# Merged blocks and a new order of a recurrent layer's work in a vision tower on eight cores

### What is the reference?

```python
def time_mix(x, v_first, p, is_first_layer):
    xx = token_shift(x) - x
    xr = x + xx * p['x_r']      # and xw, xk, xv, xa, xg in the same way
    r = xr @ p['W_r']
    w = -jax.nn.softplus(-(p['w0'] + jnp.tanh(xw @ p['w1']) @ p['w2'])) - 0.5
    k = xk @ p['W_k']
    v = xv @ p['W_v']
    if is_first_layer: v_first = v
    else: v = v + (v_first - v) * jax.nn.sigmoid(p['v0'] + xv @ p['v1'] @ p['v2'])
    a = jax.nn.sigmoid(p['a0'] + xa @ p['a1'] @ p['a2'])
    g = jax.nn.sigmoid(xg @ p['g1']) @ p['g2']
    kk = (k * p['k_k']).reshape(B, T, H, N)
    kk = kk / jnp.maximum(jnp.linalg.norm(kk, axis=-1, keepdims=True), 1e-12)
    k = k * (1.0 + (a - 1.0) * p['k_a'])
    decay = jnp.exp(-jnp.exp(w)).reshape(B, T, H, N)
    y = wkv7(rh, decay, kh, vh, -kk, kk * ah).reshape(B, T, C)
    y = group_norm_heads(y, p['ln_x_w'], p['ln_x_b'], H)
    bonus = jnp.sum(rh * kh * p['r_k'], -1, keepdims=True) * vh
    return ((y + bonus.reshape(B, T, C)) * g @ p['W_o'], v_first)
def encoder_forward(x, params):
    for i in range(6):
        att, v_first = time_mix(layer_norm(x, ln1_w, ln1_b), v_first, p, i == 0)
        x = x + att
        x = x + channel_mix(layer_norm(x, ln2_w, ln2_b), p)
```

### What was edited?

The first three stages share one block, as do the first norm and the layers. Within a layer, the norms write scaled tokens with a border column of minus the bias, the shift is taken from them, and ScalarE adds the bias. The values are centred per head by a matrix product before the recurrence uses them, so the group norm has no mean of its own. The gate's products, the bonus sums and their copies go behind the recurrence; the keys, the copies and `v_difference` get new places or engines; the first layer leaves out the step of v.

```diff
-        with ExitStack() as ctx:        # tok, relu and ffn: a block and a barrier each
+        with ExitStack() as ctx:
+            tok_sm, tok_used, tok = tok_stage(ctx, pool)
+            relu_sm, relu_used, relu = relu_stage(ctx, pool[len(tok_used):], tok_sm["h_out"])
+            ffn_sm, ffn_used, ffn = ffn_stage(ctx, pool[len(tok_used) + len(relu_used):], relu_sm["h_new"])
+            with nc.Block() as block:
...
 def norm_features
-  dve.scalar_tensor_tensor(scaled[:, m], xc[:, m], w[:, m:m + 1], rstd[:, 0], ALU.mult, ALU.mult)
-  dve.tensor_scalar(tokens[:, m], by_image(scaled[:, m]), b[:, m:m + 1], None, ALU.add)
-  dve.tensor_tensor(by_image(xx[:, m]), xn[:, m, :, 0:T], tokens[:, m], ALU.subtract)
+  dve.scalar_tensor_tensor(out[:, m, :, 1:], by_image(xc[:, m]), w[:, m:m + 1], by_image(rstd[:, 0]), ALU.mult, ALU.mult)
...
 gpsimd, in a layer
+  gps.tensor_scalar(normed1[:, :, :, 0], spread(ve("ln1_b"), 2, NB), -1.0, None, ALU.mult)
-  gps.tensor_scalar(gain[:, m], tha[:, m], derived[:, 3, m:m + 1], derived[:, 4, m:m + 1], ALU.mult, ALU.add)
+  gps.tensor_tensor(vd[:, :], vf[:, :], v[:, :], ALU.subtract)
-  gps.tensor_scalar(gain_gate[:, m], gate[:, m], vl("ln_x_w")[:, m:m + 1], None, ALU.mult)
-  gps.tensor_scalar(vstep[:, :], vd[:, :], we("first")[:, 0:1], None, ALU.mult)
-  gps.tensor_tensor(vf[:, :], vf[:, :], vstep[:, :], ALU.subtract)
...
 tensor, in a layer
-  pe.wait_ge(*at("kf_ready", 1))
-  keep_clock(pe, 1, 2)
-  pe.wait_ge(*at("b_ready", 3))
+  pe.wait_ge(*at("b_ready", 2))         # ahead of the turned products
+  widen([both(V2_BANK)[:, m] for m in range(2)], we("v2"), low_v)      # from the front to here
+  pe.wait_ge(*at("b_ready", 3))         # ahead of the gram products
...
   fourth(0)
   fourth(1)
+  for m in range(2):
+    last = pe.matmul(both(V_CENTRED)[:, m], const("centre"), v[:, m], start=True, stop=True)
+  last.then_inc(sm["v_centred"], 1)
   rest(0)
...
-  head_sums(const("heads"), rkr, RKR_SUMS, "rkr_ready", "rkr_sums")
+  pe.matmul(LOW_G, we("g1")[:, 0], mixed["x_g"][:, :], start=True, stop=False)      # from the front
+  pe.matmul(LOW_G, we("g1")[:, 1], mixed["x_v x_g"][:, :], start=False, stop=True)
...                                      # behind u_made
-  keep_clock(pe, 2, 1, 256)
+  widen([both(G2_BANK)[:, m] for m in range(2)], we("g2"), low_g)      # from the front
...                                      # behind y_made
-  head_sums(const("headavg"), y, GN_MEAN, "y_ready", "gn_mean")
-  keep_clock(pe, 5, 3)
-  head_sums(const("headavg"), sq, GN_VAR, "gn_squared", "gn_var")
+  head_sums(const("heads"), rkr, [both(RKR_SUMS)[:, m] for m in range(2)], "rkr_ready", "rkr_sums")
+  pe.wait_ge(*at("y_ready", 2))
+  keep_clock(pe, 5, 1)
+  head_sums(const("headavg"), sq, [bank_of(n) for n in GN_VAR], "gn_squared", "gn_var")
...
 vector, in a layer
+  dve.tensor_tensor(by_image(xx[:, m]), normed1[:, m, :, 0:T], normed1[:, m, :, 1:], ALU.subtract)
-  dve.tensor_copy(low_wa[64:128], LOW_WA[64:128])
-  dve.tensor_copy(low_v[:, :], LOW_V)
   kb, bk with kk_a, (before: k_final, bk with k_final), ar, (after: k_final, floor, bk with k_final), reciprocal
-  dve.tensor_tensor(vd[:, :], vf[:, :], v[:, :], ALU.subtract)
-  dve.tensor_tensor(xc[:, m], y[:, m], bank_of(GN_MEAN[m]), ALU.subtract)
-  dve.tensor_tensor(xg_c[:, m], xc[:, m], gain_gate[:, m], ALU.mult)
+  dve.tensor_tensor(xg_c[:, m], y[:, m], gain_gate[:, m], ALU.mult)
   bonus and bonus_gated: from between the far steps and U to behind xg_c
...
 scalar, in a layer
+  act.activation(by_image(tokens[:, m]), normed1[:, m, :, 1:], ACT.Identity, bias=ve("ln1_b")[:, m:m + 1])
+  act.activation(low_wa[64:128], LOW_WA[64:128], ACT.Copy)
-  kk[0], kk[1], tanh_w[0], tanh_w[1], tanh_a x2, r, grow, shrink, low_g x2, v, tanh_v x2, gate, table load, rkr x2
+  kk[0], tanh_w[0], tanh_w[1], kk[1], tanh_a x2, gain x2, grow, shrink, r, low_v, v, tanh_v x2
   power2, v_tokens
+  act.activation(v_own[:, :], both(V_CENTRED), ACT.Copy)
   nv, far1
+  low_g x2, table load, rkr x2, gate, gain_gate x2
-  act.activation(sq[:, m], xc[:, m], ACT.Square)
+  act.activation(sq[:, m], y[:, m], ACT.Square)
...
   roots of n2
+  act.activation(by_image(tokens[:, m]), normed2[:, m, :, 1:], ACT.Identity, scale=derived[:, 5, m:m + 1], bias=vl("ln2_b")[:, m:m + 1])
```

More of the change, by code:

```diff
@@ L428, in build, with gpsimd, sync @@
-            nc.all_engine_barrier(sems_to_clear=used)
+            def gpsimd(gps):
+                gps.memset(zeros[:, :], 0.0).then_inc(sm["zeros"], 1)
+            def sync(sp):
+                for j in range(0, 6, 2):
+                    sp.dma_start(patches[:, j:j + 2], dram["patches"][:, j:j + 2]).then_inc(loaded[f"embed{j // 2}"], 16)
+                    c = slice(PADM * j, PADM * (j + 2) if j < 4 else width(TOK_FIELDS[:3]))
+                    sp.dma_start(wt[:, c], dram["tok"][:, c]).then_inc(loaded[f"embed{j // 2}"], 16)
+                first = width(CONST_FIELDS[:4])
+                sp.dma_start(consts[:, 0:first], dram["consts"][:, 0:first]).then_inc(loaded["consts"], 16)
+                cut = [width(TOK_FIELDS[:n]) for n in (3, 4, 5, 8)]
+                for i, n in enumerate(["attn", "values", "mlp"]):
+                    sp.dma_start(wt[:, cut[i]:cut[i + 1]], dram["tok"][:, cut[i]:cut[i + 1]]).then_inc(loaded[n], 16)
+                sp.dma_start(cls[:, :], dram["cls"][:, :]).then_inc(loaded["cls"], 16)
+                sp.dma_start(consts[:, first:], dram["consts"][:, first:]).then_inc(loaded["masks"], 16)
+                sp.dma_start(relu_weights[:, :], dram["relu"][:, :]).then_inc(loaded["relu"], 16)
+                sp.dma_start(own[:, :], dram["ffn_own"][:, :]).then_inc(loaded["ffn"], 16)
+                sp.dma_start(ffn_weights[:, :], dram["ffn"][:, :]).then_inc(loaded["ffn"], 16)
+                sp.dma_start(early[:, :], dram["early"][0]).then_inc(loaded["early"], 16)
+                sp.dma_start(moe_weights[:, :], dram["moe"][:, :]).then_inc(loaded["moe"], 16)
@@ L576, in build, with sync, tensor, make_scores @@
-            nc.all_engine_barrier(sems_to_clear=used)
+            def sync(sp):
+                sp.wait_ge(entered, S)
+                sp.dma_start(experts[:, :, :], dram["experts"].rearrange("e p n -> p e n")).then_inc(loaded["experts"], 16)
+            def tensor(pe):
+                pe.wait_ge(entered, S)
+                norm_tensor(pe, sm, "n1", stream(H), stream(sq), stat)
+                pe.wait_ge(loaded["relu"], 16)
+                for s in range(S):
+                    pe.wait_ge(sm["n1_scaled"], s + 1)
+                    for m in range(6):
+                        if s:
+                            pe.wait_ge(sm["q_copied" if m < 3 else "k_copied"], m % 3 + 1)
+                        project(pe, [psum[:, m, 0:C]], w("w_qk")[:, :, 128 * m:128 * m + 128], xn[:, :, s]).then_inc(sm["qk_made"], 1)
+                pe.wait_ge(sm["n1_rstd"], S)
+                for n in range(S * NB):
+                    if n >= 2:
+                        pe.wait_ge(sm["v_copied"], n - 1)
+                    s, c = n // NB, n % NB * T
+                    out = psum[0:T, 6 + n % 2, 0:D]
+                    pe.matmul(out, xn[:, 0, s, c:c + T], w("w_v")[:, 0], start=True, stop=False)
+                    pe.matmul(out, xn[:, 1, s, c:c + T], w("w_v")[:, 1], start=False, stop=True).then_inc(sm["v_made"], 1)
+                def make_scores(n):
+                    if n == 0:
+                        pe.wait_ge(sm["q_copied"], 3 * S)
+                        pe.wait_ge(sm["k_copied"], 3 * S)
+                        pe.wait_ge(sm["v_copied"], S * NB)
+                    if n >= 2:
+                        pe.wait_ge(sm["h_new"], n - 1)
+                    s, c = n // NB, n % NB * T
+                    for a in range(4):
+                        r = 32 * a
+                        for g in range(3):
+                            last = pe.matmul(scores(n)[:, a, T * g:T * g + T], k[r:r + 32, g, s, c:c + T], q[r:r + 32, g, s, c:c + T],
+                                             start=True, stop=True, tile_position=(r, 0))
+                        if a % 2:
+                            last.then_inc(sm["scores_made"], 1)
+                def turn(n):
+                    pe.wait_ge(sm["o_copied"], n + 1)
+                    bank = 4 * (n % 2) + 1
+                    pe.transpose(psum[:, bank, 256:256 + T], o[0:T, n % 2, 0:128], ident[0:T, 0:T])
+                    pe.transpose(psum[0:64, bank, 384:384 + T], o[0:T, n % 2, 128:D], ident[0:T, 0:T]).then_inc(sm["turned"], 1)
+                make_scores(0)
+                keep_clock(pe, 5, 2)
+                for n in range(S * NB):
+                    if n:
+                        turn(n - 1)
+                    for a in range(4):
+                        if a % 2 == 0:
+                            pe.wait_ge(sm["att_ready"], 2 * n + a // 2 + 1)
+                        for h in range(a, NH, 4):
```

(98 more changed lines are left out.)

1190 lines of the change are left out of this document (533 added, 657 removed).

### What did one profiled run look like?

How to read it: one execution, slowest core, us unless ns; L and a number is a source line. 1 busy time by engine, 2 the same in 40 slices (tenths; PEclk the granted TensorE clock), 3 DMA queues, 4 the chain that set the end, 5 groups by cost and what they waited for, 6 DMA issues and landing times. The chain is left out here.

```text
span 398.0 us, 8938 instructions; the slowest of 8 cores (392.1 to 398.0 us)
## 1 busy us (share of the span) xinstructions
PE 363.0 (91%) x3582; PEld 281.9 (71%) x3582; DVE 193.3 (49%) x663; ACT 159.2 (40%) x436; POOL 71.2 (18%) x118
## 2 busy tenths in 40 slices
PE   6898798888888999999999999999999999998995
PEld 3666575566764886788678767787778677866895
DVE  2151132261012874387438724874487438743641
ACT  1535312222643632363236322652265226422750
POOL 0000005800003420041004100330033004200340
PEclk9999998966998999999999989999999999999999
DMA  7999795000001340224022401340135023000000
GB/s 195 332 311 329 273 283 199 0 2 0 2 0 43 145 180 4 65 122 181 4 72 114 180 4 29 159 159 25 46 140 177 8 59 127 2 2 0 2 2 14
DMA packets 5769, 39.72 MB, mean 100 GB/s; under 512 B 736, under 2 KB 1376, under 8 KB 3680
## 3 DMA queue, kind: packets, MB, share of 16 engines
q1 hardware_dynamic: 5728, 39.15, 28.7%
HBM read 39.02 MB, written 0.13 MB: 98 GB/s over the span
## 5 line engine op out<-in xcount | busy, mean ns | idle before, releaser
L91 PE MATMUL psum<-zeros 128*128 128x512 bf16 (+1 forms) x388 | 106.8, 395 | 2.6 <-POOL zeros L219 1.3
L91 PEld LDWEIGHTS psum<-zeros 128*128 128x128 bf16 x388 | 38.7, 102 | 31.7 <-issue 8.1
L1085 POOL TENSOR_TENSOR squared<-kk 128x260 f32<-128x260 f32 x6 | 3.7, 619 | 118.7 <-ACT kk L1449 118.7
L1043 ACT ACTIVATE squared<-centred 128x130 f32<-128x130 f32 x24 | 6.1, 303 | 41.8 <-DVE centred L1028 41.8
L1509 ACT ACTIVATE mix_rectified<-psum 128x130 f32<-128x130 f32 x36 | 9.0, 280 | 21.2 <-PE psum L1289 21.2
L1294 PE MATMUL psum<-mix_hidden,late_weights 128*128 128x130 f32 x144 | 17.1, 275 | 0.0
L1294 PEld LDWEIGHTS psum<-mix_hidden,late_weights 128*128 128x128 f32 x144 | 16.6, 191 | 0.0
L1499 ACT ACTIVATE squared<-centred 128x130 f32<-128x130 f32 x12 | 3.4, 312 | 29.2 <-DVE centred L1412 29.2
L1285 PE MATMUL psum<-xx,late_weights 128*128 128x130 f32 x72 | 11.6, 284 | 3.5 <-DVE xx L1428 3.5
L1432 DVE TENSOR_TENSOR mix_hidden<-mix_rectified 128x130 f32<-128x130 f32 x36 | 9.3, 295 | 11.0 <-ACT mix_rectified L1509 11.0
L148 ACT ACT_TABLE_LOAD x7 | 9.0, 1283 | 13.3 <-PEq L428 4.6
(11 more groups left out here) (414 smaller groups left out, 927.4 us busy)
## 6 DMA issues: line engine op xcount, KB each, us to landing
late_weights<-late_dram SPq DMA_DIRECT2D x6, 1797.0 KB, 8.2
early_weights<-early_dram SPq DMA_DIRECT2D x6, 1744.5 KB, 8.4
tok_weights_then_experts<-experts_dram SPq DMA_DIRECT2D x1, 5388.0 KB, 20.9
ffn_weights<-ffn_dram SPq DMA_DIRECT2D x1, 2757.0 KB, 31.2
tok_weights_then_experts<-tok_dram SPq DMA_DIRECT2D x1, 2304.0 KB, 20.3
tok_weights_then_experts<-tok_dram SPq DMA_DIRECT2D x1, 1536.0 KB, 11.1
relu_weights<-relu_dram SPq DMA_DIRECT2D x1, 1059.0 KB, 23.7
moe_weights<-moe_dram SPq DMA_DIRECT2D x1, 931.0 KB, 38.1
```

The costliest lines, as they stand in the source:

```text
L91: pe.matmul(psum[:, bank, 0:columns], zeros[:, 0:128], zeros[:, 0:columns], start=True, stop=True)
L1043: act.activation(sq[:, m], xc[:, m], ACT.Square).then_inc(sm[p + "_squared"], 1)
```

### How long did it take before?

| | |
|---|---|
| median of 3 runs | 403.09 us (402.31 to 430.65) |
| the profiled execution | 399.8 us, span of its slowest core 398.0 us |
| PE busy | 363.0 us (91%), of it 106.8 us matmuls on zeros |
| DVE busy | 193.3 us (49%) |
| ACT busy | 159.2 us (40%) |
| POOL busy | 71.2 us (18%) |
| mean granted TensorE clock | 0.963 to 0.987 over the cores |

### Did it help?

Run time went down by 3.8%.

The changed kernel takes 386.94 us (median of 4 runs, 386.11 to 387.51) beside 402.7 us for the kernel before on the same chip: 0.9621 of its time, with a 95% interval of 0.959 to 0.9652. The profiled execution took 387.51 us.

What follows compares the result with a forecast made beforehand. The dependent chain, not TensorE's own work, was taken to set the time. Some 2.5 us a layer, 15 us in six layers, plus some 3 us for borders and table loads made 18 us off 403.09 us: 385 us, range 379 to 393.

Steps and rivals of the forecast that it cites:

- A layer is one dependent chain: Layer across TensorE, VectorE and ScalarE: the chain sets its 40 us, though TensorE is called busy for 38.73 us.
- The bias of both norms: Two norms per layer: ScalarE adds the bias beside VectorE, taking out about 0.48 us each, 0.9 us per layer.
- The group mean and the bonus leave the way from y to the squares: Group norm: mean, subtraction and bonus leave, saving about 0.9 us; centring v ahead of the near inverse takes back about 0.4.
- The subtraction of v goes to GpSimd: In each layer: the subtraction of v goes to GpSimd, saving 0.39 us.
- The gate's work and its table load: ScalarE before y: gate work and table load move into its idle time and are expected done in time.
- An earlier tanh: Ahead of the decay scan: half the 0.63 us pair of scaled keys no longer precedes the tanh, saving 0.3 us.
- other keys and copies: In each layer: later keys and copies give perhaps 0.4 us more, by estimate.
- Three borders less: Block borders: three go, 0.8 us each, with the table loads some 3 us in all.
- The strongest way to the other side: Six layers: shorter fillers drop TensorE's clock, late gates behind; 12 us and more lost, 398 us; within 2% got 0.08.

### Why was the prediction right, and where its steps were not?

The forecast was 385 us within 379 to 393 us; the kernel took 386.94 us. The main cause is a shorter dependent chain in each of six layers: 37.63 us instead of 39.4 to 39.5 us. Its largest part is the new order of keys and copies ahead of the recurrence, and half of that is that VectorE's first products of the keys no longer run beside GpSimd's: one of them, ar, took 0.96 us and takes 0.42 us. From the doubled x, the input of the first layer, to the last layer's last addition the least time of a core went from 237.4 to 225.9 us, 11.5 of the 15.8 us between the medians. What the single parts are worth, each put back alone into the changed kernel: the old order of keys and copies 1.3 us a layer at full clock, and all of the gain (405.99 us) with the lowered clock that it brings; the norms' bias on VectorE 0.83 us (392.05 us); the gate and bonus sums ahead of the recurrence 0.42 us (391.31 us); the group norm's own mean 0.14 us (389.1 us). They add up to 2.7 us and not to 1.8 us, so they aren't independent. That a step taken from one engine is worth more once the others have caught up would fit, but it was not tried.

- *A layer is one dependent chain, and TensorE's share of busy time says nothing against it.* Held. VectorE's busy time fell by 11% and TensorE stayed busy, 91% before and 92% after, while the layer got 1.8 us shorter.
- *The bias of both norms, 0.9 us a layer.* Held: with the bias back on VectorE a layer took 0.83 us more. In the traces the two norms show 0.40 and 0.29 us, since ScalarE's bias operation on the second norm is not done in time and VectorE waits 0.43 us for it.
- *The group mean and the bonus leave the way from y to the squares, 0.9 us, and centring v takes back 0.4 us.* The first part measured 0.83 us. The second was mis-sized: the centring product holds TensorE for 0.64 us right ahead of the near inverse, and with it taken out VectorE's wait there fell by 0.77 us. Exchanging the two centrings alone is worth 0.14 us a layer and not the 0.5 us that the two terms make.
- *The subtraction of v goes to GpSimd, 0.39 us.* Right in size, but hidden behind the centring product. From the near matrices to their fourth powers VectorE took 4.23 us before, 4.57 us after, and 3.80 us with the centring product taken out.
- *The gate's work and its table load find idle time on ScalarE and are done in time.* Half right. VectorE didn't wait for its copies, but its second product stands in TensorE's queue between U and the last outputs that make y, 0.64 us where a filler of 0.21 us stood, and y comes 0.44 us later after U. This term was missing. It cost less than leaving the gate in front, where its copies and its table load of 1.28 us on ScalarE make VectorE start the step behind the squares 0.80 us later.
- *An earlier tanh 0.3 us, other keys and copies perhaps 0.4 us.* The step that failed most: the order of the front is worth 1.3 us a layer and was the largest part. The forecast counted links and kept their lengths. But in the old order VectorE's product ar (the keys times the decay factor that the code calls shrink) ran beside GpSimd's products and took 0.96 us, and it takes 0.42 us in the new one. With the old order and the lowered clock filled away a layer took 38.95 us; with GpSimd also held back until VectorE had made its three products, these took 0.42 us each and a layer 38.28 us. The Trainium skill, in "SBUF — State Buffer", section "Who interferes with whom", states that a VectorE instruction with two SBUF inputs contends with a GpSimd instruction that reads SBUF. The trace of the changed kernel agrees: beside a GpSimd product VectorE's k_final, with one input in PSUM, kept 0.42 us, and bk, with both in SBUF, took 0.65 us where it takes 0.42 us alone.
- *Three borders less, 3 us.* Somewhat too high. The wait that the term was taken from did shrink: at the first front border the first subtraction of a norm waits 0.81 us instead of 1.68 us, at the second 0.81 or 1.3 us by core instead of 1.54 us or more; at the border that is left it waits 2.05 instead of 1.71 us. On cores with as much lowered clock in the front stages, the stretch from the first stage's end to the doubled x took 1.8 to 2.2 us less without the two front borders (75.7 against 73.7 to 73.9 us), and the border ahead of the layers adds 0.25 us. With the borders put back the kernel took 390.12 us, with an interval that overlaps. In the two profiled executions less shows, 75.7 against 75.2 us on the best cores, since on those the granted clock in the second stage was 1.00 before and 0.91 after. GpSimd's first work of the third stage now runs beside that stage, but other cores with the same front kept 1.00 there, so what lowers the clock stays open.
- *The strongest way to the other side, a clock lowered in every layer.* It did not come in this kernel, whose layers all ran at full clock in the trace, but it was the right rival. With the gate behind the recurrence and the keys in the old order TensorE waited 1.93 us for ar in a layer read, its clock fell to the lower level for 6 us behind that wait, 26 of the 40 layers timed on its eight cores were longer by 1.4 us or more, and the kernel took 405.99 us. Eight fillers in that wait brought 393.89 us and no lowered clock in a layer. So the moved gate needs either the new order or such fillers.

That the total came out within 2 us is in part luck. Per layer the forecast was 2.5 us and the chain got 1.8 to 1.9 us shorter: the front was undersized by up to 0.6 us, but the two products in TensorE's way cost 0.8 us more than was allowed for them, and by the put-back runs the parts are worth less together than alone. Six layers and the three borders so make about 13.5 us of the forecast 18 us. The medians lie 15.8 us apart, and no trace shows where the rest lies.

### What carries over to other kernels?

When an operation moves, list who runs beside it at the old and at the new place: its length can change by more than the link that is saved, as that of a VectorE operation with two SBUF inputs did beside GpSimd's products (0.96 and 0.42 us). Work that leaves an engine's queue also leaves a hole; where the hole is on TensorE, look at the clock behind it before calling the move free; one of 1.93 us cost 3 us here. And price a product moved to a "late" place by what waits behind it in the same queue.

### What did the runs show of the hardware that was not expected?

- VectorE and GpSimd slow each other, and only with certain operands. ar (128x256, two SBUF inputs) takes 0.42 us alone, 0.95 us beside GpSimd's difference of v, and 0.61 us in the first layer, where GpSimd makes a copy in that place. The difference, too, has two inputs in SBUF. GpSimd's difference takes 0.91 us then and 0.73 us with VectorE out of its way. Beside GpSimd's key gain, which reads one tensor, bk and ar keep 0.43 and 0.42 us, and it is the gain that grows, from 1.22 to 1.58 us. In the changed kernel:

```profile
L1332 DVE TENSOR_TENSOR ar<-kk,shrink x6: 418/420/422, 136.6 to 324.8; 128x256 f32<-128x256 f32 x6
```

and with the old front:

```profile
L1346 DVE TENSOR_TENSOR ar<-kk,shrink x6: 614/953/954, 136.3 to 343.0; 128x256 f32<-128x256 f32 x6
```

- With the old front, a wait of 1.93 us on TensorE and twelve products of 64x64 in 0.45 us behind it were followed by a granted clock of 0.50 for 6 us, which made the layer 3.1 us longer (42.12 against 38.97 us). It did not fall in every layer with nearly the same wait: the next layer of that core, with 1.79 us, kept its full clock. The Trainium skill, in "TensorE: Matmul & The Clock Gate", section "What's actually happening", says that the throttled state is the default and that activity releases it; the fall behind the wait, and its absence once eight fillers stood in the wait (405.99 and 393.89 us), agree.
